# Closing a graph attention kernel: the last graph's second layer in two row halves of 128 instead of all rows per step

## The edit

The unit of the closing stage is now one row tile `t` with half of the heads: `LAST` lists (0, 0), (0, 1), (1, 0), (1, 1). The scores, the row minima, the exponentials, the turns, the values, both layer norms, the feed-forward product and the store of row tile 0 come ahead of those of row tile 1 on each engine. The fourth step's row sums come out of the exponentials, as those of the other steps did, in place of a reduction on VectorE. The addition of epsilon moves from GpSimd to VectorE for the last graph's layer norms of layer 1. The 8 idle matmuls after the test product and the 4 after each of two turns are gone. PSUM banks are dealt out anew, and the last graph's residual has a buffer of its own (`x1`). The previous graph's centring and rescaling move behind the last graph's first layer norm on VectorE. The diff, cut to its core (most removed lines are left out; they stand in the functions above):

```diff
--- before.py
+++ after.py
@@ names @@
-        B_LAST_LV, B_LAST_HN, B_LAST_N1T, B_LAST_FFN = 5, (7, 6), (3, 2), (5, 4)
-        B_LAST_X = 5
-        B_LAST_TN = (0, 1, 3, 0)
+        B_LAST_LV, B_LAST_X, B_LAST_FLAG = 5, 5, 3
+        B_LAST_ROWS, B_LAST_TN = (1, 0, 3, 1), (0, 3, 1, 0)
+        B_LAST_RV, B_LAST_HN, B_LAST_N1T, B_LAST_FFN = (6, 0), (7, 1), (6, 0), (5, 2)
+        LAST = [(t, half) for t in range(NT) for half in range(2)]
+        last_x2k = x1
@@ GpSimd @@
+                def root(k, t):
+                    var, done = (last_var, last_rstd) if t == 0 else (ln_var[k].sem, ln_rstd[k].sem)
+                    pool.wait_ge(var, k - LN_H + 1 if t == 0 else ln_var[k].at(graph))
+                    nc.gpsimd.tensor_tensor(rstd[:, k, 1, t:t + 1], rstd[:, k, 0, t:t + 1], power[:, t:t + 1], ALU.pow).then_inc(done, 1)
+                pool.wait_ge(ln_done[LN_M].sem, ln_done[LN_M].at(graph))
+                residual(last_x2k).then_inc(x2k_done.sem, 1)
+                pool.wait_ge(ln_mv[LN_H].sem, ln_mv[LN_H].at(before))
+                make_rstd(LN_H, before)
+                pool.wait_ge(ln_mv[LN_O].sem, ln_mv[LN_O].at(before))
+                make_rstd(LN_O, before)
+                for k in (LN_H, LN_O):
+                    for t in range(NT):
+                        root(k, t)
             def body(g0, g1, g2, g3):
+                if closing(g1):
+                    return closing_end(g1)
+                if closing(g0):
+                    return
@@ ScalarE, closing_end @@
+                def exp_of(u):
+                    t, half = LAST[u]
+                    act_e.wait_ge(low_r_done.sem, low_r_done.at(graph, u + 1))
+                    for a in range(2):
+                        p = 2 * half + a
+                        for k in range(NG):
+                            last = nc.scalar.activation(last_rows[u][:, a, k], last_rows[u][:, a, k], ACT.Exp,
+                                                        scale=-1.0, bias=low_r[:, p, k, t:t + 1],
+                                                        accum_out=den_r[:, t, k * GH + p:k * GH + p + 1])
+                        if u == 3 and a == 0:
+                            last.then_inc(last_rows_act, 1)
                     last.then_inc(exp_r_done.sem, 1)
...
                 act_e.wait_ge(turned_mm.sem, turned_mm.at(graph, 3))
-                copy(probs[:, :, 2], pair[B_LAST_TN[2]][:]).then_inc(last_probs_act, 1)
+                for a in range(2):
+                    last = copy(probs[:, :, a, :, P:], pair[B_LAST_TN[2]][:, a].rearrange("p k (c n) -> p k c n", c=NT))
+                last.then_inc(last_probs_act, 1)
                 act_e.wait_ge(turned_mm.sem, turned_mm.at(graph))
-                copy(probs[:, 1, 3], pair[B_LAST_TN[3]][:, 1]).then_inc(last_probs_act, 1)
+                copy(probs[:, :, 3, :, P:], pair[B_LAST_TN[3]][:, 1].rearrange("p k (c n) -> p k c n", c=NT)).then_inc(last_probs_act, 1)
+                act_e.wait_ge(last_pv, 1)
+                copy(att[:, :, 0:P], bank(B_LAST_RV[0])[:, :, 0:P]).then_inc(last_att, 1)
                 act_e.wait_ge(pvr_mm.sem, pvr_mm.at(graph))
-                copy(att[:, :, 0:P], bank(B_RV)[:, :, 0:P]).then_inc(last_att, 1)
-                copy(att[:, :, P:], bank(B_RV)[:, :, P:]).then_inc(att_r_done.sem, 1)
+                copy(att[:, :, P:], bank(B_LAST_RV[1])[:, :, P:]).then_inc(att_r_done.sem, 1)
@@ VectorE, closing_end @@
+                def block_statistics(k, t, src):
+                    nc.vector.bn_stats(stats[:, k, t], src).then_inc(ln_stats[k].sem, 1)
+                    dve.wait_ge(ln_stats[k].sem, ln_stats[k].at(graph, t + 1))
...
+                    nc.vector.bn_aggr(mv[:, k, t], stats[:, k, t]).then_inc(ln_mv[k].sem, 1)
+                    dve.wait_ge(ln_mv[k].sem, ln_mv[k].at(graph, t + 1))
+                    nc.vector.tensor_tensor(rstd[:, k, 0, t:t + 1], mv[:, k, t, 1:2], eps[:, t:t + 1], ALU.add
+                                            ).then_inc(last_var if t == 0 else ln_var[k].sem, 1)
...
+                def block_centre(k, t, src, gain):
+                    nc.vector.scalar_tensor_tensor(last_n1[:, t], src, mv[:, k, t, 0:1], norm[:, gain], ALU.subtract,
...
+                def block_rescale(k, t, offset):
+                    dve.wait_ge(ln_mid[k].sem, ln_mid[k].at(graph, t + 1))
+                    if t == 0:
+                        dve.wait_ge(last_rstd, k - LN_H + 1)
+                    else:
+                        dve.wait_ge(ln_rstd[k].sem, ln_rstd[k].at(graph))
+                    nc.vector.scalar_tensor_tensor(last_n1[:, t], last_n1[:, t], rstd[:, k, 1, t:t + 1], offset,
+                                                   ALU.mult, ALU.add).then_inc(ln_done[k].sem, 1)
...
+                def block_heads(t):
+                    dve.wait_ge(last_turned, t + 2)
+                    nc.vector.tensor_tensor(last_n1[:, t].rearrange("p (h d) -> p h d", h=H),
+                                            bank(B_LAST_HN[t])[:, t].rearrange("p (h d) -> p h d", h=H),
...
+                    dve.wait_ge(last_scaled, t + 2)
+                    block_statistics(LN_H, t, last_n1[:, t])
...
                 row_minima(0)
+                row_minima(1)
                 dve.wait_ge(rv_mm.sem, rv_mm.at(graph))
                 nc.vector.tensor_copy(v_r[:], bank(B_LAST_LV)).then_inc(rv_done.sem, 1)
-                row_minima(1)
                 row_minima(2)
                 dve.wait_ge(n1t_hi_done.sem, n1t_hi_done.at(before))
...
                 row_minima(3)
...
+                for u in range(2):
+                    t, half = LAST[u]
+                    dve.wait_ge(turned_mm.sem, turned_mm.at(graph, u + 1))
+                    for a in range(2):
+                        last = nc.vector.tensor_copy(probs[:, :, 2 * half + a, :, 0:P],
+                                                     pair[B_LAST_TN[u]][:, a].rearrange("p k (c n) -> p k c n", c=NT))
+                    last.then_inc(last_probs_dve, 1)
                 nc.vector.tensor_tensor(lowest[:], lowest[:], known[:], ALU.min).then_inc(lowest_done.sem, 1)
+                dve.wait_ge(exp_r_done.sem, exp_r_done.at(graph, 2))
+                nc.vector.reciprocal(rden_r[:, 0], den_r[:, 0]).then_inc(last_scaled, 1)
+                dve.wait_ge(last_turned, 1)
+                nc.vector.tensor_copy(probs[:, :, 2, :, P:], pair[B_LAST_TN[3]][:, 0].rearrange("p k (c n) -> p k c n", c=NT)).then_inc(last_probs_dve, 1)
+                dve.wait_ge(lowest_done.sem, lowest_done.at(graph))
+                nc.vector.tensor_scalar(bad[:], lowest[:], float(NT * N), None, ALU.is_lt).then_inc(bad_done, 1)
                 dve.wait_ge(ffn_mm.sem, ffn_mm.at(before))
                 statistics(LN_O, tiles(bank(B_FFN)), before)
+                dve.wait_ge(last_scaled, 1)
+                block_heads(0)
+                block_centre(LN_H, 0, last_n1[:, 0], LG1)
+                dve.wait_ge(exp_r_done.sem, exp_r_done.at(graph))
+                nc.vector.reciprocal(rden_r[:, 1], den_r[:, 1]).then_inc(rden_done.sem, 1)
+                dve.wait_ge(rden_done.sem, rden_done.at(graph))
+                block_heads(1)
+                block_rescale(LN_H, 0, norm[:, LB1])
+                block_centre(LN_H, 1, last_n1[:, 1], LG1)
+                block_rescale(LN_H, 1, norm[:, LB1])
                 dve.wait_ge(ln_mv[LN_O].sem, ln_mv[LN_O].at(before))
                 centre(LN_O, tiles(bank(B_FFN)), LG2, result)
+                block_low(0)
+                block_low(1)
                 dve.wait_ge(ln_mid[LN_O].sem, ln_mid[LN_O].at(before))
                 dve.wait_ge(ln_rstd[LN_O].sem, ln_rstd[LN_O].at(before))
                 rescale(LN_O, result, lambda t: x2k[:, t])
...
+                dve.wait_ge(last_ffn, 1)
+                block_statistics(LN_O, 0, last_ffn_tiles[0])
+                block_centre(LN_O, 0, last_ffn_tiles[0], LG2)
                 dve.wait_ge(bad_mm, 1)
-                nc.vector.tensor_copy(flag[:], bank(0)[0:1, 0, 0:1]).then_inc(flag_ready, 1)
...
+                nc.vector.tensor_copy(flag[:], bank(B_LAST_FLAG)[0:1, 0, 0:1]).then_inc(flag_ready, 1)
                 dve.wait_ge(x2k_done.sem, x2k_done.at(graph))
-                rescale(LN_O, last_n1, lambda t: x2k[:, t])
+                block_rescale(LN_O, 0, last_x2k[:, 0])
+                dve.wait_ge(last_ffn, 2)
+                block_statistics(LN_O, 1, last_ffn_tiles[1])
+                block_centre(LN_O, 1, last_ffn_tiles[1], LG2)
+                block_rescale(LN_O, 1, last_x2k[:, 1])
@@ TensorE @@
+            def closing_masks(u):
...
+                t = LAST[u][0]
+                for a in range(2):
+                    for k in range(NG):
+                        mm(pair[B_LAST_ROWS[u]][:, a, k], ident_b, off_q[:, t], start=k == 0, stop=False, skip_group_check=True)
...
+            def closing_rows(units):
...
                 for k in range(NG):
...
```

(119 more changed lines are left out.)

64 lines of the change are left out of this document (22 added, 42 removed).

## What the kernel has to compute

```python
q, k, v = heads(x @ Wq), heads(x @ Wk), heads(x @ Wv)       # 8 x 256 x 32
e = einsum('hqd,hkd->hqk', q, k)
e = where(e >= 0, e, 0.2 * e)
attn = softmax(where(adj > 0, e, -9e15), axis=-1)
h = einsum('hqk,hkd->hqd', attn, v).transpose(1, 0, 2).reshape(256, 256)
out = layernorm(h, g1, b1)
out = concatenate([out, x], axis=-1) @ Wffn.T
out = layernorm(out, g2, b2) + x
```

## Where the time went without the edit

| | before |
|---|---|
| time, median of 3 runs | 428.64 us (428.63 to 428.99) |
| the profiled execution's own time | 427.21 us |
| span of the profiled execution, slowest core | 425.3 us |
| spans of the 8 cores | 423.6 to 425.3 us |
| TensorE busy | 398.9 us (94%) |
| VectorE busy | 363.7 us (86%) |
| ScalarE busy | 264.0 us (62%) |
| GpSimd busy | 208.6 us (49%) |

### One profiled run, no edit

The page is one execution under the profiler, slowest core; times in us unless marked ns, Lnnn a source line. Parts: engine busy times, 40 slices in busy tenths (PEclk is TensorE's granted clock), DMA queues, the critical chain, the costliest instruction groups (busy, mean ns, idle before and its releaser), DMA issues.

```text
span 425.3 us, 9699 instructions; the slowest of 8 cores (423.6 to 425.3 us)
## 1 busy us (share of the span) xinstructions
PE 398.9 (94%) x3748; PEld 346.8 (82%) x3748; DVE 363.7 (86%) x902; ACT 264.0 (62%) x553; POOL 208.6 (49%) x234
## 2 busy tenths in 40 slices
PE   8798989999999999999999899999999999999882
PEld 7668977899788986898888887898788977897771
DVE  5798984888899978998899879998899979886893
ACT  3354525796559763895479663995478654882830
POOL 3423478235763658255844558354934566261030
PEclk9999999999999999999999999999999999999997
DMA  7791823362162515172244406081335316000001
GB/s 182 172 253 61 209 68 86 90 145 79 26 151 57 156 39 135 41 172 77 67 110 99 131 22 165 12 198 52 94 84 131 93 27 149 2 25 2 2 25 33
DMA packets 29271, 39.58 MB, mean 93 GB/s; under 512 B 3816, under 2 KB 17952, under 8 KB 29088
## 3 DMA queue, kind: packets, MB, share of 16 engines
q1 hardware_dynamic: 29216, 38.88, 35.8%
HBM read 14.69 MB, written 2.10 MB: 39 GB/s over the span
## 4 chain that ended last, share of the span: by engine, by line
PE 57%; DVE 28%; ACT 4%; POOL 4%; issue 2%; DMA 2%; SPq 1%; POOLq 0%; DVEq 0%; ACTq 0%
PE pair L1308 29%; PE pair L1335 11%; DVE leaky_s L974 4%; PE pair L1359 4%; PE pair L1323 3%; PE pair L1474 3%; DVE stats L906 3%; PE pair L1428 3%; DVE mx_a L984 2%; DVE qk L990 2%; DVE pair L965 2%; PE pair L1349 2%; POOL rstd L480 2%; DVE x L921 2%; SPq L345 1%
## 5 line engine op out<-in xcount | busy, mean ns | idle before, releaser
L644 ACT ACTIVATE leaky_s<-leaky_s,low_r 128x256 f32<-128x256 f32 x124 | 61.4, 498 | 12.7 <-DVE low_r L974 11.8
L484 POOL TENSOR_TENSOR act_r_lo<-act,act_r_hi 128x512 fp32r<-128x512 f32 x32 | 44.9, 1405 | 45.2 <-DVE act_r_hi L1219 32.5
L478 POOL TENSOR_TENSOR rstd<-mv,eps 128x2 f32<-128x2 f32 x32 | 7.3, 228 | 93.8 <-DVE mv L910 93.8
L637 ACT ACTIVATE leaky_s<-pair 128x1024 f32<-128x1024 f32 x28 | 28.8, 1029 | 37.6 <-PE pair L1349 33.7
L331 POOL TENSOR_TENSOR probs<-probs,rel 128x512 f32<-128x512 f32 x28 | 33.1, 1202 | 16.5 <-DVE rel L1117 14.6
L632 ACT ACTIVATE probs<-pair 128x1024 f32<-128x1024 f32 (+1 forms) x30 | 30.2, 1010 | 16.9 <-PE pair L1359 16.5
L974 DVE CUSTOM_DVE_ANT_0 leaky_s<-pair,off_q 128x256 f32<-128x256 f32 x112 | 40.5, 417 | 0.0
L984 DVE TENSOR_REDUCE mx_a<-pair 128x4 f32<-128x1024 f32 x32 | 38.2, 1219 | 1.9 <-PE pair L1428 1.4
L965 DVE TENSOR_TENSOR pair<-pair,leaky_s 128x1024 f32<-128x1024 f32 x28 | 34.4, 1228 | 4.4 <-ACT leaky_s L637 4.3
L1359 PE MATMUL pair<-ident,leaky_s 128*128 128x128 f32 x248 | 32.3, 274 | 1.8 <-ACT v_a L632 1.5
L684 ACT ACTIVATE probs<-pair 128x1024 f32<-128x1024 f32 x32 | 31.8, 1024 | 2.7 <-PE pair L1464 2.6
(11 more groups left out here) (248 smaller groups left out, 1190.0 us busy)
## 6 DMA issues: line engine op xcount, KB each, us to landing
stack_a<-qk SPq DMA_DIRECT2D x84, 128.0 KB, 2.3
stack_r<-qk SPq DMA_DIRECT2D x84, 128.0 KB, 2.4
xt<-in_xT SPq DMA_DIRECT2D x8, 256.0 KB, 3.6
adj_a<-in_adjT SPq DMA_DIRECT2D x8, 256.0 KB, 3.4
xn<-in_x SPq DMA_DIRECT2D x8, 256.0 KB, 3.0
adj_q<-in_adj SPq DMA_DIRECT2D x8, 256.0 KB, 3.6
out<-n SPq DMA_DIRECT2D x7, 256.0 KB, 2.2
leaky_s<-in_w SPq DMA_DIRECT2D x3, 512.0 KB, 10.0
```

Of the source, the lines that this page charges most:

```text
L484: return nc.gpsimd.tensor_tensor(dst, src, hi, ALU.subtract)
L644: last = nc.scalar.activation(rows[:, k, t], rows[:, k, t], ACT.Exp, scale=-1.0, bias=low_r[:, p, k, t:t + 1], accum_out=den_r[:, t, k * G ...
```

## Measured

The kernel needs nearly the same time, 0.45% more.

| | before | after |
|---|---|---|
| time, median | 428.63 us (6 runs) | 430.30 us (6 runs, 429.56 to 431.26) |
| ratio to before, 95% interval | | 1.0045 (1.0033 to 1.0056) |
| span of the profiled execution | 425.3 us | 426.6 us |
| mean granted clock of the 8 cores | 0.992 to 0.996 | 0.981 to 0.986 |

What follows compares the result with a forecast made beforehand. The prediction took one engine-to-engine chain as the bound: 408.2 + 8.2 + 5.0 gives 421.4, about 0.9 us later than before, with perhaps 0.1 given back by the store. It forecast 429.6 us, range 428.5 to 430.8.

Steps and rivals of the forecast that it cites:

- One chain from engine to engine sets the end: Where the change acts, one chain passing between engines, not throughput, sets the end; what is won or lost there shows in full.
- The gain ahead of the division, 2.7 us: Scores to VectorE's first division: packed score products take about 0.9 us instead of 1.70; division starts about 408.2 instead of 410.89.
- its terms (1.8 + 0.4 + 0.45): Behind the last exponentials, about 405.0: ScalarE copies 1.8 us, first half of the attention 0.4, two turns on TensorE 0.45.
- 8.2 us from the division to the end of the second low part: VectorE runs two halves' blocks in turn, then waits for the second low part, done 2.2 us later: 8.2 us in all.
- 5.0 us for the previous graph's rescale and two last blocks: After the second low part, VectorE's previously hidden 0.88 us rescale and two blocks of statistics, centring and rescaling: 5.0 us together.
- The clock: TensorE is idle more; a fall of its granted clock ahead of the first half's products would add about 1 us.
- The store gives back perhaps 0.1 us: At the end, a store that no longer shares the queues gives back perhaps 0.1 us.
- The other side, 427.7 us: First half reaches VectorE near 407, second's block overlaps better with GpSimd and TensorE: 427.7 us; faster by over 0.2% given 0.17.

## Looking back

### Why the prediction was right in direction and short in size

The forecast was 429.6 us, 1.0 us slower than the 428.64 before, within 428.5 to 430.8; 430.30 was measured, 1.67 us slower. Ahead of the last graph's first division on VectorE 2.69 us were won; from there to the last rescale 4.12 us were lost. The main cause of the outcome is the order of one item in a tail split into row halves, while engines work through their lists strictly in order: TensorE turned the second half only behind the first half's products, VectorE stood 2.58 us in front of the second low part, and the previous graph's rescale and both halves' last layer norms queued behind it. With that one turn moved ahead of the products and nothing else changed, the kernel ran at 0.9972 (0.9957 to 0.9987) of the time before, in place of 1.0045. That turn is 1.97 of the 4.12 us. With idle matmuls that kept the clock up added to it, another 0.67 us went (11.67 to 11.00 us for the stretch). The remaining 1.48 us (11.00 against 9.52 before) match the previous graph's centring and rescaling, which the change had moved behind the division: there they held up VectorE by 0.79 and 0.73 us, an estimate from the rows of the kernel with order and clock mended. Put back ahead of the division by themselves, they delayed it by 0.51 us and still brought the end of the last rescale 1.03 us forward (0.77 on cores where the clock had fallen as early as in the changed kernel's profile). With the tail put back to all rows at once, and order, clock and layer norm mended by it, the kernel ran at 0.9927 (0.9900 to 0.9954).

- **One chain from engine to engine sets the end: held.** No engine's busy total moved by more than 1.6 us, and moving one turn, which adds no work, took 1.97 us off the chain and the kernel below the time before. That what is won there shows in full is not borne out to the tenth: the times moved by more than the stretches did, as said below.
- **The gain ahead of the division, 2.7 us: held in number, and in part by luck.** The first two units' score products took 0.98 us (0.9 forecast, 1.70 before). The last exponentials ended at 405.16 (405.0), and the division began at 408.40 (408.2). Counted from the first score product, it came 2.69 us earlier. But the path in between was another. The forecast ran it over ScalarE's copies, 1.8 us. They took 1.54 and ended at 406.70; ScalarE then waited 0.34 us for the first half's value products. These and the second half's filled TensorE from 405.89 to 407.92, and the first half's turn stood behind both and ran from 407.86. The forecast had no term for the value products; its terms (1.8 + 0.4 + 0.45) reach only 407.65 of the 408.2, so a term that was too long and hand-overs that were not listed came near the measured sum.
- **8.2 us from the division to the end of the second low part: right in mechanism.** It took 8.79 us: 5.78 to the end of the first low part (about 6.0 forecast) and 3.01 from there to the end of the second, where 2.2 were forecast. With the clock kept up by idle matmuls the latter took 2.14 and the whole 7.92, so the sum was 0.3 too long and left out 0.87 that the clock took.
- **5.0 us for the previous graph's rescale and two last blocks: held**, at 4.85 us (417.19 to 422.04).
- **The clock: this is the step that failed.** The forecast named a fall of TensorE's clock ahead of the first half's products at about 1 us, but kept it out of the sum. It did fall, after TensorE had been idle from 409.35 to 412.12. Two products side by side then took 0.80 instead of 0.51 us, and the turn 0.63 instead of 0.38. With idle matmuls in those gaps and no other edit, the stretch from the division to the last rescale shrank from 13.64 to 12.78 us, and the kernel ran at 1.0001 (0.9984 to 1.0017) of the time before. The change had taken away 8 idle matmuls that stood at just that place. A second profile of the changed kernel showed the same fall, and in both the products ran at 0.50 on all 8 cores.
- **The store gives back perhaps 0.1 us: not refuted.** From the last rescale to the end of the span it took 4.56 us in place of 4.89 on the profiled cores, but 4.61 in place of 4.78 in the mean of the 8 cores, each of which scatters by more than that. The rescales that the two halves' stores wait for ended 2.0 us apart; before, both lay in one group of 0.88 us.
- **The other side, 427.7 us, if the second half overlapped better: did not come about**, but it named the right lever. It takes a different order of one turn, and then about 0.3% is won.

By stretches, +4.12 us in the tail, -2.69 ahead of it and -0.33 behind it make +1.10; the medians say +1.67. The two profiles of the changed kernel give +1.10 and +0.91, while the times allow 1.4 to 2.4 in the first comparison and 0.9 to 2.8 in the second. With the one turn moved, the time fell by 3.1 us (0.73%) and the stretches by 2.14; what makes up the rest stays open.

Whether the split of the tail costs something of its own stays open. With order and clock both mended, the closing took 31.49 us from the first score product to the end of the span, with a tail of all rows 31.28. The division came 0.75 us earlier in halves, and the last rescale came 1.49 us later behind it. But the second kernel also had the previous graph's centring and rescaling ahead of the division, and the 1.52 us that they take behind it in the first are as much as that difference. By this estimate the halves behind the division cost VectorE nothing, and win nothing there either. A kernel in halves with all three mended was not measured.

### What to carry to other kernels

Splitting a serial chain into halves can pay where each half lets another engine start earlier, as from the scores to the values here (2.69 us earlier, of which 0.51 came from moving the previous graph's layer norm out of the way); where the same engine does nearly all the work of both halves, as VectorE behind the division, nothing was won by it. Work that is moved out of the way at one place must be counted where it lands: the moved layer norm held up VectorE by about 1.5 us there. When a stage is split, every engine's list must be checked for an item that feeds the neighbour but stands behind a longer one: the neighbour's list stops there, with everything ready behind it. And whoever removes idle matmuls from a thin tail should first read the granted clock of the windows in which the next products will run.

### What the runs showed of the hardware

- The reciprocal root on GpSimd shrinks little with its data: 0.72 and 0.74 us for 128x1 elements in the first layer norm after, 0.69 to 0.76 for 128x2 in the closing before. Halving the rows doubled the number of roots at little less each. In the last layer norm, the 128x1 form took 0.54 us, where 128x2 had taken 0.69.
- Two rescales of 128x256 on VectorE in one group take 0.88 us, and a single one 0.48, so a pair in a row took 0.08 us less than two single ones; the small operations around them (carrier copy 0.15, aggregate 0.17, addition 0.16) run once more for the second half.
- The granted clock fell at different moments for the same work. In the changed kernel TensorE did nothing from 409.35 to 412.12, and its first turn already ran slow (0.68 us). With the second turn moved ahead, after the same 2.77 us of idleness, core 0 turned at 0.50 (0.69 us), while the slowest core turned twice at 1.00 (0.44 us each) and stood at 0.50 only from 415 on, ahead of the products. In the kernel before it fell between 420 and 421, behind the last product (417.59), where it changed nothing.
